# First attention of a ViT tower: scores as fp32 products of 14 rows, without pieces in DRAM

**Trace summary.** One profiled execution on the slowest core, in us unless ns is written; L12 is line 12 of the kernel. 1 busy time (PEld: TensorE's weight loads), 2 busy tenths in 40 slices (PEclk: granted clock), 3 DMA queues, 4 the chain that ended last, 5 costly groups with the idle time before them and its releaser, 6 DMA issues.

```text
span 379.2 us, 7451 instructions; the slowest of 8 cores (362.1 to 379.2 us)
## 1 busy us (share of the span) xinstructions
PE 303.9 (80%) x2734; PEld 239.6 (63%) x2734; DVE 227.0 (60%) x500; ACT 188.8 (50%) x299; POOL 87.8 (23%) x104
## 2 busy tenths in 40 slices
PE   0137726398679899999999999999998899797864
PEld 0002515255557767878887888879787788576643
DVE  3552421372286774386985987768686767656822
ACT  6401203615124334627578486595866564557650
POOL 5116752543576511013020211000100102010000
PEclk9999999999995855999999999999999999999996
DMA  7999979969999621665735891870621701716000
GB/s 186 242 225 235 232 93 218 209 136 178 210 226 210 159 43 38 81 113 97 97 78 87 162 158 37 138 105 0 119 28 38 118 25 48 116 51 110 3 16 16
DMA packets 35321, 44.37 MB, mean 117 GB/s; under 512 B 11456, under 2 KB 32406, under 8 KB 35286
## 3 DMA queue, kind: packets, MB, share of 16 engines
q1 hardware_dynamic: 35286, 43.91, 59.4%
HBM read 35.42 MB, written 8.47 MB: 116 GB/s over the span
## 4 chain that ended last, share of the span: by engine, by line
PE 46%; DMA 16%; ACT 12%; SPq 10%; DVE 6%; issue 5%; POOL 3%; DVEq 0%; POOLq 0%
DMA xs<-in_x_dram 11%; SPq L592 8%; PE banks L1076 6%; PE banks L851 6%; PE banks L1159 6%; DMA kept<-pieces 4%; ACT stack L1171 4%; PE banks L962 3%; PE banks L824 3%; PE banks L1036 3%; PE banks L871 3%; PE banks L1074 3%; PE banks L874 2%; PE banks L1089 2%; POOL xs L730 2%
## 5 line engine op out<-in xcount | busy, mean ns | idle before, releaser
L824 PE MATMUL banks<-stack 104*128 104x197 bf16 (+2 forms) x384 | 49.6, 249 | 8.2 <-ACT stack L1171 4.5
L851 PE MATMUL banks<-stack 96*69 96x197 bf16 (+2 forms) x384 | 50.2, 256 | 2.2 <-DMA stack<-kept 0.6
L1374 DVE TENSOR_REDUCE part<-xs 112x14 f32<-112x896 f32 (+1 forms) x24 | 31.4, 1315 | 32.7 <-POOL xs L730 10.9
L824 PEld LDWEIGHTS banks<-stack 104*128 104x128 bf16 (+1 forms) x384 | 35.3, 112 | 14.6 <-ACT stack L1171 7.0
L851 PEld LDWEIGHTS banks<-stack 96*69 96x69 bf16 (+1 forms) x384 | 36.9, 113 | 11.4 <-issue 3.5
L1171 ACT ACTIVATE stack<-banks 8x788 bf16<-8x788 f32 x48 | 39.4, 821 | 7.9 <-PE banks L862 6.9
L740 POOL TENSOR_TENSOR pieces<-rest,pieces 128x591 bf16<-128x591 f32 x8 | 10.5, 1317 | 89.7 <-ACT pieces L1171 89.7
L827 PE MATMUL banks<-causal_t,ident_b 128*128 128x128 bf16 (+1 forms) x192 | 26.8, 228 | 0.0
L1171 ACT ACTIVATE pieces<-banks 128x591 bf16<-128x591 f32 x16 | 10.7, 667 | 32.0 <-PE banks L1089 15.4
L871 PE MATMUL banks<-p,va 128*32 128x197 f32 x384 | 24.8, 340 | 0.4 <-ACT p L1321 0.2
L1076 PE MATMUL banks<-wp,o_t 128*128 128x192 f32 x96 | 24.1, 396 | 0.0
(11 more groups left out here) (199 smaller groups left out, 721.6 us busy)
## 6 DMA issues: line engine op xcount, KB each, us to landing
xs<-in_x_dram SPq DMA_DIRECT2D x24, 784.0 KB, 13.0
stack<-kept SPq DMA_DIRECT2D x128, 73.9 KB, 4.7
kept<-pieces SPq DMA_DIRECT2D x48, 147.8 KB, 2.8
stack<-kept SPq DMA_DIRECT2D x32, 147.8 KB, 4.6
out_dram<-y SPq DMA_DIRECT2D x8, 96.0 KB
p<-in_L_ffn_Wqkv_dram SPq DMA_DIRECT2D x1, 432.0 KB
out_dram<-y SPq DMA_DIRECT2D x8, 51.8 KB
p<-in_L_attn_w_attn_dram SPq DMA_DIRECT2D x1, 288.0 KB
```

The lines of the kernel that those rows point to most:

```text
L824: ins = pe.matmul(dst, key(i, n, h, KR)[:, k0:k1], query(i, n, h, KR)[:, queries:T], start=True, stop=(n == 1))
L851: ins = pe.matmul(bank[:, k, 0:nk], query(i, n, h, GR)[:, q0:q1], key(i, n, h, GR)[:, 0:nk], start=not first, stop=(not masked or (first a ...
L1374: return dve.tensor_reduce(part[i % 2][:, t, :], x_buffer(i, t)[:, 0:rows * IMG].rearrange("p (r j w) -> p j r w", r=rows, w=P), AX.XY, AL ...
```

**Timings so far.**

- time, median of 3: 378.4 us (373.55 to 383.16)
- span of the profiled execution: 379.2 us on its slowest core (362.1 to 379.2)
- PE (TensorE) busy, matmul records: 303.9 us (80%), 2734
- DVE (VectorE) busy: 227.0 us (60%)
- ACT (ScalarE) busy: 188.8 us (50%)
- POOL (GpSimd) busy: 87.8 us (23%)
- moved by DMA: 44.37 MB, 117 GB/s over the span
- x: 24 transfers of 784.0 KB, 13.0 us from issue to landing
- pieces to DRAM (`kept`): 48 transfers of 147.8 KB, 2.8 us
- pieces back (`stack`): 128 of 73.9 KB and 32 of 147.8 KB, 4.7 and 4.6 us

**Computes.**

```python
def _L0_tok_ref(x, channel_weights):              # x (64, 12, 224, 224)
    pooled = x.reshape(B, C, n, 16, n, 16).sum(axis=(3, 5))       # n = 14
    return einsum('bcij,ce->bije', pooled, channel_weights).reshape(B, 196, 192)

def _L0_attn_ref(x, w_attn, b_attn, w_proj, b_proj):              # 12 heads of 16, T = 197
    q, k, v = split(x @ w_attn + b_attn, 3)
    scores = where(causal, -inf, einsum('bhqd,bhkd->bhqk', q, k) * 192 ** -0.5)
    return einsum('bhqk,bhkd->bhqd', softmax(scores), v) ... @ w_proj + b_proj

h = concatenate([cls_tok, _L0_tok_ref(x, channel_weights)])
h = h + _L0_attn_ref(_layernorm(h), ...)          # causal
h = h + _L0_ffn_ref(_layernorm(h), ...)
# _L0_ffn_ref: a softmax router picks 2 of 8 low-rank experts (rank 16), whose sum is added
# to qkv; then attention without a mask, 12 heads of 16, and a projection
```

**Change tried.** The first attention no longer makes q, k and v. Its weights are folded at the start: `w_scores[t]` is, per head, the 14 x 14 product of the key and the query sides, and `w_values` is the value side times the output projection. Per image `kq1` gives keys of 14 rows per head, copied to SBUF once (`keys1`), four heads on four groups of 32 partitions. Scores are fp32 products of 14 rows (17 with the maxima), four heads into four PSUM banks; the mask is added by one product per bank. The attention's values are the 14 rows themselves (`vt1`). The pieces, `kept` and `stack` of the first attention are gone.

```diff
-            def raw(i, n, step, tile, heads):          # n = 0, the first attention
-                        pe.matmul(bank, ident_b[:], causal[:]..., start=True, stop=False)
-                        ins = pe.matmul(bank[:, k, 0:nk], query(i, n, h, GR)[:, q0:q1],
-                                        key(i, n, h, GR)[:, 0:nk], ...)
-                            ins = pe.matmul(bank[:, k, T0:T], ident_b[0:rows, 0:rows], causal[0:rows, 0:T1], ...)
+            def raw_groups(i, step, tile, thirds):
+                for x, t in enumerate(thirds):
+                    for j in range(HG):
+                        pe.matmul(banks_of[:, j, pitch * x:pitch * x + nk], ptn[i % 2][RG * j:RG * j + NQ, q0:q1],
+                                  keys[i % 2][RG * j:RG * j + NQ, t, 0:nk], start=(x == 0), stop=False)
+                for j in range(HG):
+                    late = banks_of[:, j, 0:pitch * n].rearrange("p (t k) -> p t k", t=n)[:, :, q0:nk]
+                    ins = pe.matmul(late, ident_b[0:rows, 0:rows], causal[0:rows, 0:rows].unsqueeze(1).broadcast_to([rows, n, rows]),
+                                    start=False, stop=True)
+            def shifted_groups(i, step, tile, thirds):
+                for x, t in enumerate(thirds):
+                    for j in range(HG):
+                        rows = slice(RG * j, RG * j + NQ + HT)
+                        pe.matmul(banks_of[:, j, pitch * x:pitch * x + T - k0], keys[i % 2][rows, t, k0:k1], ptm[i % 2][rows, k0:T],
+                                  start=(x == 0), stop=False)
...
+                elif step == "kq1":
+                    for t, r in ((0, 0), (2, RG), (1, 0)):
+                        ins = pe.matmul(place("kq1", i)[:, SL * t:SL * t + T], w_scores[r:r + NQ, t, :], ptn[i % 2][r:r + NQ, 0:T],
+                                        start=True, stop=True)
...
+                elif step == "shifted1":                # VectorE, in place of three copies on ScalarE
+                    dve.tensor_tensor(ptm[i % 2][:], ptn[i % 2][:, 0:T], place("mt1", i)[:, 0:T], ALU.add).then_inc(dve_done, 1)
...
-        pairs = [ctx.enter_context(nc.psum_tensor(f"banks{2 * n}_{2 * n + 1}", [128, 4 * SL], F32)) for n in range(N_PAIRS)]
+        psum = ctx.enter_context(nc.psum_tensor("banks", [128, 16 * SL], F32))
+            count, bank = divmod(SLOTS[step][i], 10)
+            return psum[:, 2 * SL * bank:2 * SL * (bank + count)]
...
-    "mx1_0": (3, 1, 1, 1, 1, 2, 2, 2),                 # 5 and 4 steps: a pair of banks each
+    "mx1_0": (42, 41, 42, 40, 42, 40, 41, 40),         # 3 and 3 steps: four banks each
```

The values of both attentions and the router's results are copied out of PSUM by ScalarE before VectorE uses them:

```diff
+                elif step == "taken1":                  # and taken2, of av2
+                    act.wait_ge(pe_done, at(i, "av1"))
+                    copy(taken[0][i % 2][:], tiles("av1", i)[:, 0:3, 0:T])
+                elif step == "routed":
+                    act.wait_ge(pe_done, at(i, "route"))
+                    copy(routed[i % 2][:], tiles("route", i)[:, 0:2, 0:128 + E])
-                    dve.wait_ge(pe_done, at(i, "av2"))
-                    dve.stream_shuffle(den[1][i % 2][:], tiles("av2", i)[:, 0:3, 0:T], ...)
+                    dve.wait_ge(act_done, at(i, "taken2"))
+                    dve.stream_shuffle(den[1][i % 2][:], taken[1][i % 2][:], ...)
```

```diff
+                if step in LOADS:                       # ScalarE
+                    t = int(step[4])
+                    last = XT * i + t - X_TILES
+                    if last >= 0:
+                        act.wait_ge(dve_done, at(last // XT, f"pooling{last % XT}"))
+                    act.dma_start(x_buffer(i, t)[:], x_tile(i, t)).then_inc(x_landed(i, t)[0], 16)
```

More of the change, by code:

```diff
@@ new lines @@
+    "max_ones2": (683,),
+    "masks": (0,),
+    "weight_pads": (464,),
+    "pads": (180,),
+    "load_cen": (0,),
+    "load_wa": (81,),
+    "weights_a": (690,),
+    "weights_b": (961,),
+    "weights_c": (200,),
+    "weights_d": (1384,),
+    "centre": (471,),
+    "cen_turn": (565,),
+    "cen_turned": (609,),
+    "cen_gram": (641,),
+    "gram_rows": (1153,),
+    "fold": (2248,),
+    "folded": (2650,),
+    "side_turn": (2724,),
+    "sides": (2802,),
+    "fold_scores": (2911,),
+    "fold_values": (7173,),
@@ L241 @@
+    "scores_fold": (3100,),
+    "values_fold": (7355,),
+    "turn_q": (9679,),
+    "turned_q": (9809,),
+    "turn_k": (9390,),
+    "turned_k": (9535,),
+    "turn_v": (9319,),
+    "turned_v": (9455,),
+    "turn_b": (6914,),
+    "turned_b": (7108,),
+    "spaced_b": (5753,),
+    "spaced_p": (10090,),
+    "turn_p": (10388,),
+    "turned_p": (10582,),
+    "turn_r": (9264,),
+    "turned_r": (9408,),
 }
@@ L247 @@
 SLOTS = {
-    "pooled": (10, 10, 11, 10, 10, 11, 7, 7),
-    "gram": (10, 10, 11, 11, 6, 7, 4, 9),
-    "var": (11, 10, 11, 7, 10, 11, 8, 11),
-    "spread": (11, 10, 11, 10, 7, 9, 7, 11),
[15 rows of a table removed]
-    "route": (6, 11, 9, 11, 6, 9, 11, 11),
-    "hwt": (6, 8, 6, 7, 7, 9, 11, 8),
[17 rows of a table removed]
-    "cen_turn": (11,),
-    "cen_gram": (11,),
-    "fold": (0,),
-    "turn_q": (2,),
-    "turn_k": (0,),
-    "turn_v": (2,),
-    "turn_p": (0,),
-    "turn_r": (11,),
+    "pooled": (17, 11, 14, 12, 11, 16, 17, 10),
+    "gram": (17, 10, 17, 17, 17, 15, 17, 15),
+    "var": (17, 17, 17, 10, 17, 16, 11, 17),
+    "spread": (10, 17, 14, 17, 15, 14, 14, 17),
[4 rows of a table added]
+    "route": (14, 17, 17, 11, 17, 17, 10, 17),
+    "hwt": (17, 14, 14, 10, 17, 15, 17, 16),
[17 rows of a table added]
+    "cen_turn": (17,),
+    "cen_gram": (17,),
+    "fold": (20,),
+    "turn_q": (17,),
+    "turn_k": (15,),
+    "turn_v": (16,),
+    "turn_b": (20,),
+    "turn_p": (20,),
+    "turn_r": (14,),
[8 rows of a table added]
+    "side_turn": (17,),
+    "fold_scores": (17,),
+    "fold_values": (26,),
 }
@@ L320 @@
 N_DMAS = {"store": 2}
-for _n in "12":
+for _n in "2":
     for _p, _c in (("high", 5), ("middle", 3), ("low", 2)):
@@ L343 @@
          for engine, steps in STEPS.items()}
-VALUE = {job: n + 2 for jobs in ORDER.values() for n, job in enumerate(jobs)}
+LOADS = ("load0", "load1", "load2")
+VALUE = {job: n + 2 for jobs in ORDER.values() for n, job in enumerate(j for j in jobs if j[0] not in LOADS)}
 def at(i, *steps, before=(), depth=1):
@@ L376, in build @@
     KR = GR + 2 * QH
+    RG, HG = 32, 4
+    HT = H // HG
+    BK = 128 // RANK
+    BP = 3 * D // BK
     SL = 256
@@ L441, in build @@
         big = [sb(f"big{k}", [XP, XT, NP * NP]) for k in range(2)]
-        pt = [sb(f"pt{n}", [NQ, TP]) for n in range(PT_DEPTH)]
+        pt = [sb(f"pt{n}", [128, TP]) for n in range(PT_DEPTH)]
         prod = sb("prod", [C + 1, TP])
         tok_var = sb("tok_var", [128, 2])
-        rstd_tok = sb("rstd_tok", [128, 2, NQ])
-        ptn = [sb(f"ptn{k}", [NQ, TP]) for k in range(2)]
+        rstd_tok = sb("rstd_tok", [128, 2, HG, RG])
+        ptn = [sb(f"ptn{k}", [128, TP]) for k in range(2)]
+        ptm = [sb(f"ptm{k}", [128, T]) for k in range(2)]
+        keys = [sb(f"keys{k}", [128, HT, T]) for k in range(2)]
+        max_cols = sb("max_cols", [128, 2, HG, RG])
         max_rows = sb("max_rows", [128, QH], BF16)
         pad_col = sb("pad_col", [128, 2])
-        pieces = [sb(f"pieces{n}", [128, 3, MB, T], BF16) for n in (1, 2)]
-        rest = [sb(f"rest{n}", [128, MB, T]) for n in (1, 2)]
-        stack = [[sb(f"stack{n}_{k}", [128, HB, MB, T], BF16) for k in range(2)] for n in (1, 2)]
-        kept = [nc.dram_tensor(f"kept{n}", (3, 128, MB * T), BF16, kind="Internal").ap() for n in (1, 2)]
-        mxp = [sb(f"mxp{n}", [128, 2, MB, 32], BF16) for n in (1, 2)]
-        va = [sb(f"va{n}", [128, 2, H, 32]) for n in (1, 2)]
-        mx = [sb(f"mx{n}", [128, 2, H]) for n in (1, 2)]
+        pieces = sb("pieces", [128, 3, MB, T], BF16)
+        rest = sb("rest", [128, MB, T])
+        stack = [sb(f"stack{k}", [128, HB, MB, T], BF16) for k in range(2)]
+        kept = nc.dram_tensor("kept", (3, 128, MB * T), BF16, kind="Internal").ap()
+        mxp = sb("mxp", [128, 2, MB, 32], BF16)
+        va = [sb("va1", [128, 2, 1, 32]), sb("va2", [128, 2, H, 32])]
+        mx = sb("mx", [128, 2, H])
         p0 = [sb(f"p0_{n}", [128, H, T]) for n in (1, 2)]
@@ L481, in build @@
         hwt = [sb(f"hwt_{k}", [128, TP]) for k in range(2)]
+        routed = [sb(f"routed{k}", [128, 2, 128 + E]) for k in range(2)]
         rm = sb("rm", [128, 2])
@@ L503, in build @@
         mask_made = sem("mask_made")
-        clears = [(t[:], 0.0) for t in (*mx, *mxp)] + [(t[:, T:TP], 0.0) for t in (*pt, *ptn, prod)] + [(rstd_tok[:], 1.0)]
+        clears = [(t[:], 0.0) for t in (w1, k_side, qv_side, va[0], max_cols, mx, mxp)]
+        clears += [(t[:, T:TP], 0.0) for t in (*pt, *ptn, prod)] + [(rstd_tok[:], 1.0)]
         const_made = sem("const_made")
@@ L549, in build @@
             ],
-            "weights_c": [(nat_b[:, m, :].rearrange("p (e r) -> p e r", e=E), bm_src[m]) for m in range(6)],
```

(227 more changed lines are left out.)

502 lines of the change are left out of this document (180 added, 322 removed), and 267 rows, old and new, of tables (PLAN, SLOTS, STEPS).

**Forecast.** From 50 to 150 us, near-saturated transfers, the wait for the first pieces and a low clock bound the kernel; afterwards TensorE does. 378 us minus 28 regained, with TensorE's work even, gave 350 us, range 328 to 376.

**Effect.** New time over old: 1.101, so slower.

The changed kernel takes 415.0 us (median of 5 runs, 414.52 to 415.33) where the kernel before takes 378.9 (median of 5, 373.55 to 383.16): ratio 1.101, 95% interval 1.080 to 1.122, slower. Three of the five executions show one die somewhat longer than the other at a lower clock and two don't, and their times are the same, so all five are used. In the profiled execution the cores fall into two groups, 387 to 396 us and 409 to 413 us; what follows is read on single cores, and as means of all eight where it says so.

What follows compares the result with a forecast made beforehand.

Steps and rivals of the forecast that it cites:

- 28 us come back from the early stretch: From 50 to 150 us, 52 us are lost; removing the pieces' transfers returns a little over half, 28 us.
- TensorE's own work is even: Per image, new score and mask products on TensorE take 8.9 us against 9.1 us for the old, so no change.
- The four row groups overlap: First attention's 14-row fp32 score products run concurrently on four row groups: 0.067 us per record, 6.5 us per image.
- If they don't overlap, 413 us: Strongest rival: score products cost 0.40 us each, eight images add 63 us; slower by over 2% had chance 0.13.
- Four-bank PSUM claims may leave TensorE waiting: Score products claiming four PSUM banks may make TensorE wait for its readers, eating an unsized part of the 28 us.
- Three more copies out of PSUM: The change adds three PSUM copies, while removing three 0.82 us shift copies on ScalarE; no size given for the added ones.

**Why the prediction was wrong.**

The main cause of the slower kernel is TensorE's clock. The change replaced score products of 96 rows by fp32 products that fill 14 (or 17) of the 32 rows in each of four row groups, and with them TensorE spends 140 us of its busy time at 1.2 GHz instead of 83 (means of eight cores). That is a loss of about 28 of the 31 us by which the mean core grew. With those products taking all 32 rows, the added ones adding nothing to the sums, and nothing else changed, the kernel took 383.85 us instead of 415.0, and busy time at the lower level was 84 us again.

The Trainium skill, page "TensorE: Matmul & The Clock Gate", Part 1, gives 1.2 and 2.4 GHz as the two levels and says that the throttled state is the default and activity releases it. The two levels agree with the trace, in which the same six records take 2.22 or 1.17 us. But busy time alone was not what released it here: from 125 to 150 us the slowest core was busy 25.00 of 25.00 us at a granted clock of 0.50.

Point by point:

- **"28 us come back from the early stretch."** This step failed. From 50 to 150 us the kernel before got through as many matmul records as take 48 us later on. The prediction put the 52 us lost to transfers, to the wait for the first attention's pieces and to a low clock, and took over half back, with nothing set against it for the clock. On the slowest core TensorE's idle time made up only 24 us of that stretch, and 65 us were busy time at 1.2 GHz. The changed kernel cut the idle time there to 7.5 us, but was busy 86 us at 1.2 GHz: counted at half, 17 us gained and 11 lost again. After 150 us the clock then stayed low where it had been high (busy at 1.2 GHz 45 us instead of 10, means of eight cores), and idle time grew from 22 to 30 us. The bytes were worth nothing as far as they were tested: the kernel before with 8 of its 44 MB taken away, all from the third image on, took 382.75 us, ratio 1.002. The wait for the pieces of the first two images, and the two hops through DRAM of all images, stayed in that run.
- **"TensorE's own work is even."** 8.9 us of new products per image were set against 9.1 of old ones, at the rates of the upper level. Both were priced too high. Over the records at the upper level, each counted from the end of the one before it, the old scores and masks take about 5.7 us per image and the new ones about 7.1: the 39 old mask products, most of 0.03 to 0.06 us, had been given the 0.105 us of a score product of 197 columns. Over eight images, with all other steps, the work grew by 7 to 9 us of 258, so the balance was near by errors that largely cancel. What was missing was the level: the sum took for granted that the new products would run at 2.4 GHz, although the trace before had a granted clock of 0.75 and 0.64 from 100 to 150 us.
- **"The four row groups overlap."** Right, and better than assumed: 24 records of 14 rows and 128 columns take 0.88 us, 0.037 each, and the 96 records of an image 0.045 each, where 0.067 were taken. The Trainium skill, same page, Part 3, says that products on different row groups run concurrently; the trace agrees.
- **"If they don't overlap, 413 us."** This was the strongest rival of the forecast. The measured 415.0 us stands beside its number by coincidence: it named the right engine and the wrong mechanism.
- **"Four-bank PSUM claims may leave TensorE waiting."** This can be part of the 8 us by which idle time grew after 150 us. On the slowest core that time is spread over many waits for ScalarE and VectorE, none longer than 3.7 us, and no run separates them.
- **"Three more copies out of PSUM", and x on ScalarE's queue.** The copies cost nothing that can be measured: each done twice, the kernel took 414.5 us. x issued by SyncE again gave 408.1 us in two runs, with 6 us less idle time on TensorE; the prediction gave this move no term.

The change would not have been faster at the clock of before either: with 32 rows it is at 1.008 (1.004 to 1.012). Its smaller ScalarE load and smaller traffic did not shorten it, its work is 7 to 10 us larger, and of the 12 us of idle time that the mean core saved up to 150 us, 8 come back later. Why a core falls when it does (cores 1, 2 and 5 were low from about 110 to 135 us, cores 0, 4 and 6 from 114 to 120 up to 171, in the same program) these runs leave open.

**What to carry to other kernels.**

Price a product by its duration at the level of the clock at which it will run, and read that level from the duration of a product seen at both; the granted clock of a page shows 1.00 where no record stands. Where products use few rows of a row group, try the whole group over zeros: here it added no time to the products and was worth 31 us of 415. Before counting on bytes that go, shrink the transfers in the old kernel and keep their number and order: it costs a few lines and shows what the bytes are worth.

**What the runs showed of the hardware.**

- Rows that add nothing count for the clock: with 32 rows, 15 to 18 of them zero in at least one operand, the first recorded rise came at 50 to 97 us (by core) instead of 85 to 113, and after 150 us TensorE was busy 21 us at 1.2 GHz instead of 45 (means of eight cores). The products took the same time (0.88 us for 24 records in both).
- TensorE can be busy without a recorded gap and stay at 1.2 GHz for long: on the slowest core of the changed kernel the recorded level is the lower one from 120 to 171 us, with TensorE busy for 25.00 us of the stretch of 25 from 125 to 150 us.
- In none of the seven profiles, all with eight cores at work, did a core's record hold a level other than 0.5 or 1.0; values between in the rows are means of a stretch.
